# Output projection pieces, a value projection and the LayerNorm chain of the tail in another order, in an audio encoder with attention and a mixture of experts

## The edit

The plan of the filling work is another one: the value projection `v(2, 0)` goes from unit 0 to the place ahead of unit 0, and the output pieces stand nearly all between a unit's scores and the product of the unit before (`fill_a`), not behind that product (`fill_b`). For the first pair of heads ScalarE copies two of the four quadrants of the keys and VectorE two (before: three and one). On VectorE and GpSimd the LayerNorm steps of the three stacks after the last unit interleave in another order. On TensorE only the first quarter of the first expert's up projection is cut in two by token columns, the other three are made in one pass each after all stacks are there; the counts of the matmuls on zeros change.

```diff
--- before.py
+++ after.py
@@ -87,7 +87,7 @@
 
 
 WARM = (6, 1, 11, 3)
-TAIL_WARM = (3, 3, 3)
+TAIL_WARM = (2, 1, 5, 2)
 RAW_SLOTS, SPLIT_SLOTS = 4, 3
 ECOLS = KC * HIDDEN + HK * DIM
 PIECES = 4
@@ -268,12 +268,12 @@
         def qk(p, first=0, end=4):
             return ("project", [(kind, hc) for hc in (2 * p, 2 * p + 1) for kind in "qk"][first:end])
 
-        before_units = [v(0, 0), ("turn 1", 1), v(0, 1), v(1, 0), ("turn 1", 2), v(1, 1), qk(0)]
-        fill_a = {0: [v(2, 0), qk(1, 0, 1)], 1: [qk(1, 1, 3)], 2: [qk(1, 3, 4), v(2, 1)], 3: [qk(2, 0, 2)], 4: [qk(2, 2, 4)],
-                  5: [qk(3, 0, 1), ("out", 0)], 6: [qk(3, 1, 3)], 7: [qk(3, 3, 4), ("out", 1)], 8: [("out", 2), ("out", 5)],
-                  9: [], 10: [], 11: []}
-        fill_b = {0: [], 1: [], 2: [], 3: [], 4: [], 5: [], 6: [("out", 3)], 7: [("out", 4)], 8: [("out", 6)],
-                  9: [("out", 7)], 10: [("out", 8)], 11: [("out", 9)]}
+        before_units = [v(0, 0), ("turn 1", 1), v(0, 1), v(1, 0), ("turn 1", 2), v(1, 1), qk(0), v(2, 0)]
+        fill_a = {0: [qk(1, 0, 1)], 1: [qk(1, 1, 3)], 2: [qk(1, 3, 4), v(2, 1)], 3: [qk(2, 0, 2)], 4: [qk(2, 2, 4)],
+                  5: [qk(3, 0, 1), ("out", 0)], 6: [qk(3, 1, 3)], 7: [qk(3, 3, 4), ("out", 3)], 8: [("out", 1), ("out", 4)],
+                  9: [("out", 2), ("out", 6)], 10: [("out", 5), ("out", 7)], 11: [("out", 8)]}
+        fill_b = {u: [] for u in range(UNITS)}
+        fill_b[UNITS - 1] = [("out", 9)]
         plan = before_units + [it for u in range(UNITS) for it in (*fill_a[u], *fill_b[u])]
         first_unit = [ORDER.index((0, s)) for s in range(STACKS)]
         last_unit = [ORDER.index((PAIR_COUNT - 1, s)) for s in range(STACKS)]
@@ -287,6 +287,9 @@
 
         def k_count(i):
             return sum(it[0] == "k" for it in items[:i + 1])
+
+        def act_quadrants(it):
+            return Q4 - 1 if it[1] >= 2 else Q4 - 2
 
         def slot_free(engine, it):
 
@@ -744,15 +747,17 @@
 
             pe.wait_ge(gate_split, 2)
             gate(0)
-            up(0, range(HK), 0, TILE)
+            up(0, range(0, 1), 0, TILE)
             turn(1, 1, TURN_BANK[1])
+            keep_warm(TAIL_WARM[3], OUT_BANK[1])
             pe.wait_ge(out_read, STACKS)
             turn(1, 2, TURN_BANK[2])
             split_ready(STACKS + 2)
             gate(1)
             split_ready(STACKS + 3)
             gate(2)
-            up(0, range(HK), TILE, REAL)
+            up(0, range(0, 1), TILE, REAL)
+            up(0, range(1, HK))
             up(1, range(0, 2))
             turn_roots()
             up(1, range(2, HK))
@@ -854,7 +859,7 @@
                         continue
                     if it[1] == 0:
                         act.wait_ge(kbd_zero, 1)
-                    for b in range(Q4 - 1):
+                    for b in range(act_quadrants(it)):
                         rows_ = slice(32 * b, 32 * b + 32)
                         cp = act.activation(kbd[rows_, slot, :, b, :], ps[rows_, bank, 0:TOK].rearrange("p (g t) -> p g t", t=GT),
                                             ACT.Copy)
@@ -1036,8 +1041,8 @@
             ln_root(2, 0)
             ln_root(2, 1)
             ln_root(3, 0)
+            ln_root(3, 1)
             ln_root(2, 2)
-            ln_root(3, 1)
             ln_root(3, 2)
             pool.wait_ge(den_ready, 1)
             pool.tensor_tensor(gden[0:TILE, 1, :], gden[0:TILE, 0, :], power[0:TILE, 0:1].broadcast_to([TILE, STACKS]), ALU.pow)\
@@ -1160,13 +1165,16 @@
             def k_copy(steps):
 
                 for it in (it for what, some in steps if what == "project" for it in some if it[0] == "k"):
-                    i, slot, rows_ = item_at[it], it[1] % KSLOTS, slice(32 * (Q4 - 1), P)
+                    i, slot = item_at[it], it[1] % KSLOTS
                     dve.wait_ge(proj_mm, i + 1)
                     slot_free(dve, it)
                     if it[1] == 0:
                         dve.wait_ge(kbd_zero, 1)
-                    dve.tensor_copy(kbd[rows_, slot, :, Q4 - 1, :],
-                                    ps[rows_, proj_bank(i), 0:TOK].rearrange("p (g t) -> p g t", t=GT)).then_inc(k_rest, 1)
+                    for b in range(act_quadrants(it), Q4):
+                        rows_ = slice(32 * b, 32 * b + 32)
+                        cp = dve.tensor_copy(kbd[rows_, slot, :, b, :],
+                                             ps[rows_, proj_bank(i), 0:TOK].rearrange("p (g t) -> p g t", t=GT))
+                    cp.then_inc(k_rest, 1)
 
             k_copy(before_units)
             dve.wait_ge(ld_consts, 16)
@@ -1269,18 +1277,18 @@
             out_stats(1)
             out_mean(1)
             residual(0)
-            attended(UNITS - 1)
             residual_moments(0)
             centred(1)
+            attended(UNITS - 1)
+            residual(1)
+            residual_moments(1)
+            normalize(3, 0)
             out_stats(2)
             out_mean(2)
             centred(2)
-            normalize(3, 0)
-            residual(1)
-            residual_moments(1)
+            turned(1, 0, TURN_BANK[0])
             residual(2)
             residual_moments(2)
-            turned(1, 0, TURN_BANK[0])
             normalize(3, 1)
             normalize(3, 2)
             turned(1, 1, TURN_BANK[1])
```

## What the kernel has to compute

```python
h = tok(x, ...)                       # convolutions, gelu, rope, RMS norm -> (64, 5, 256)
# attention: 32 heads of 32 within each clip of 5 frames
qkv = layernorm(h) @ w_qkv
dots = einsum('bhnd,bhmd->bhnm', q, k) * scale
out = einsum('bhnm,bhmd->bhnd', softmax(dots), v) @ w_out + b_out
h = h + layernorm(out) * ln_gamma + ln_beta
# experts: 8 of them, the two best of each token, weighted
xt = layernorm(h)
top_w, top_i = top_k(softmax(xt @ Wg), 2)
h2 = square(relu(einsum('td,edh->teh', xt, W1)))
h = h + einsum('te,ted->td', combine, einsum('teh,ehd->ted', h2, W2))
```

## The kernel as it stood

| | |
|---|---|
| median of 3 runs | 178.41 us (177.68 to 179.69) |
| the profiled execution: its time, its span | 177.58 us, 175.8 us |
| mean granted TensorE clock | 0.941 |
| busy, PE / DVE / ACT / POOL | 157.3 / 100.6 / 89.9 / 75.0 us |

### Its profile

One profiled execution on the slowest core, in us unless ns is written; L12 is line 12 of the kernel. 1 busy time (PEld: TensorE's weight loads), 2 busy tenths in 40 slices (PEclk: granted clock), 3 DMA queues, 4 the chain that ended last, 5 costly groups with the idle time before them and its releaser, 6 DMA issues.

```text
span 175.8 us, 4474 instructions
## 1 busy us (share of the span) xinstructions
PE 157.3 (90%) x1720; PEld 133.1 (76%) x1723; DVE 100.6 (57%) x254; ACT 89.9 (51%) x212; POOL 75.0 (43%) x101
## 2 busy tenths in 40 slices
PE   7989998969999999966693989998979999999991
PEld 2678655857888787744561979998878999999990
DVE  2949988334767455554758115627686676573701
ACT  3682392585666455343300012748867986663601
POOL 8600034937856111245244102663478876505000
PEclk9999999999999999999579555899999999999999
DMA  5999639940000600000000000291333300000002
GB/s 153 352 354 366 241 77 375 370 137 6 0 4 14 232 4 0 4 4 4 0 4 2 0 0 0 69 343 69 107 137 115 124 0 6 0 0 0 4 0 75
DMA packets 10902, 16.47 MB, mean 94 GB/s; under 512 B 705, under 2 KB 6658, under 8 KB 10882
## 3 DMA queue, kind: packets, MB, share of 16 engines
q1 hardware_dynamic: 10592, 16.00, 26.8%
q10 hardware_dynamic: 290, 0.18, 0.3%
HBM read 15.86 MB, written 0.33 MB: 92 GB/s over the span
## 4 chain that ended last, share of the span: by engine, by line
PE 66%; DVE 11%; issue 7%; ACT 6%; DMA 5%; SPq 2%; POOL 1%; DVEq 0%; ACTq 0%
PE ps L378 15%; PE ps L379 12%; PE ps L380 12%; DMA qkv_raw<-in_w_qkv 5%; PE ps L595 5%; PE ps L715 4%; PE ps L713 4%; PE ps L712 4%; PE ps L576 4%; ACT hid_hi L925 2%; DVE qkv_hi L1087 2%; DVE qkv_lo L1092 2%; PE ps L570 1%; ACT relu L926 1%; PE ps L451 1%
## 5 line engine op out<-in xcount | busy, mean ns | idle before, releaser
L1017 POOL TENSOR_TENSOR exp_lo<-raw,exp_hi 128x512 fp32r<-128x512 f32 x28 | 36.1, 1313 | 19.1 <-ACT exp_hi L886 19.1
L378 PE MATMUL ps<-xT_hi,exp_hi 128*128 128x320 f32 (+2 forms) x72 | 24.2, 337 | 0.2
L380 PE MATMUL ps<-xT_hi,exp_lo 128*128 128x320 f32 (+2 forms) x72 | 23.6, 328 | 0.0
L379 PE MATMUL ps<-xT_lo,exp_hi 128*128 128x320 f32 (+2 forms) x72 | 23.6, 328 | 0.0
L925 ACT ACTIVATE hid_hi<-relu 128x320 fp32r<-128x320 f32 x32 | 14.9, 464 | 14.6 <-DVE relu L1342 10.5
L712 PE MATMUL ps<-hid_hi,exp_hi 128*128 128x320 f32 x64 | 20.1, 314 | 1.8 <-DVE hid_lo L1351 1.7
L713 PE MATMUL ps<-hid_lo,exp_hi 128*128 128x320 f32 x64 | 19.8, 309 | 0.0
L715 PE MATMUL ps<-hid_hi,exp_lo 128*128 128x320 f32 x64 | 19.8, 309 | 0.0
L886 ACT ACTIVATE exp_hi<-raw 128x512 fp32r<-128x512 f32 x32 | 19.5, 619 | 0.0
L1009 POOL TENSOR_TENSOR prob<-prob,ssum 128x240 f32<-128x240 f32 x12 | 7.8, 648 | 25.6 <-DVE ssum L1200 25.6
L378 PEld LDWEIGHTS ps<-xT_hi,exp_hi 128*128 128x128 f32 x72 | 15.7, 218 | 1.0 <-DVE hid_lo L1351 1.0
(11 more groups left out here) (176 smaller groups left out, 371.3 us busy)
## 6 DMA issues: line engine op xcount, KB each, us to landing
raw<-in_W SPq DMA_DIRECT2D x16, 512.0 KB, 5.8
qkv_raw<-in_w_qkv SPq DMA_DIRECT2D x6, 512.0 KB, 11.1
w_s<-in_w SPq DMA_DIRECT2D x3, 640.0 KB, 6.6
raw<-in_w_out SPq DMA_DIRECT2D x1, 1024.0 KB
rows_s<-in_rows SPq DMA_DIRECT2D x1, 384.0 KB, 10.8
xw_s<-in_xw SPq DMA_DIRECT2D x1, 256.0 KB, 3.0
xw_s<-in_xw SPq DMA_DIRECT2D x1, 224.0 KB, 3.2
consts_s<-in_consts SPq DMA_DIRECT2D x1, 170.0 KB, 10.8
```

The source lines that it names most:

```text
L378: pe.matmul(dst, w_hi, x_hi, start=(start and i == 0), stop=False)
L379: pe.matmul(dst, w_hi, x_lo, start=False, stop=False)
L380: last = pe.matmul(dst, w_lo, x_hi, start=False, stop=(stop and i == len(pairs) - 1))
L1017: pool.tensor_tensor(exp_lo[:, slot, a], raw[:, j % RAW_SLOTS, a], exp_hi[:, slot, a].bitcast(F32), ALU.subtract).then_inc(raw_low_pool, 1)
```

## Timing with the edit

Run time went down by 8.9%.

The changed kernel takes 162.89 us, the median of four runs, against 178.79 us for the kernel before beside it: ratio 0.911 (0.903 to 0.918), 15.9 us less. The forecast was 166.4 us, between 162.5 and 171. Ratios are taken over the fast executions of each kernel alone, those within 1.5% of its fastest, so they need not equal the quotient of the medians.

What follows compares the result with a forecast made beforehand. TensorE was taken to bound the kernel, except where it idles and then runs at half clock. 6.5 us by the last unit and 5.5 us in the tail gave 178.4 - 12 = 166.4 us, range 162.5 to 171.

Steps and rivals of the forecast that it cites:

- The idle time of the late units is filled: Late attention units: output pieces fill three TensorE gaps, 5.1 us of idle, removing 3.4 + 0.9 us of it.
- Up to the last probability-value product 6.5 us go: Attention units: 5.6 us of idle removed, 0.6 us taken off for waits, 1.0 us for clock and 0.5 us for filling added.
- 0.6 us for new waits: Attention units: taken off the 5.6 us of removed idle, for waits that appear when the units run closer.
- 1.0 us on the clock: Last unit: with the gaps full, the drop to half clock at 83 us should not come, 1.0 us.
- 0.5 us on less filling in the last unit: Last attention unit: shorter filling saves 0.5 us.
- were to give 1.3 us: Ahead of the first scores: six value-projection matmuls fill the 1.44 us key-copy wait, shorter ScalarE copy hidden; 1.3 us of idle removed.
- The tail gives 5.5 us: Behind the last unit: 5.5 us taken for the uncut up projection, the LayerNorm chain and the faster clock.
- 3.9 us of it to the uncut quarters of the up projection: Tail: 18 of 24 matmuls of 120 columns join full-width passes, 0.21 us each, 3.9 us less at half clock.
- the 3.5 us put on it: Tail: if five filling matmuls keep the clock up, gate and up projection run near twice as fast, another 3.5 us.
- The prediction's three prices for the tail: Tail: 3.9 us for the uncut up projection, about 1 us for the LayerNorm chain, 3.5 us for the clock.
- The LayerNorm chain gains about 1 us for the first stack and nothing for the last: Tail: the LayerNorm chain gains about 1 us for its first stack and nothing for its last.
- The rival: Units wait on VectorE, GpSimd, ScalarE beyond the gaps' gain; wide matmuls all at half clock: 181 us; slower given 0.02.

## Review

### Why the prediction was right, and which of its terms were mis-sized

The 15.9 us have two causes of nearly equal size that add up: moved work that fills idle TensorE in the attention units, and a tail (all between the last unit and the experts) that runs at full clock with a shorter LayerNorm chain. With the new order of the units alone the kernel takes 0.943 of its time before, and with the new tail alone 0.937. In the traces the units lose 6.7 to 7.4 us and the tail 8.4 us, and the expert stage behind them stays at 62.6 us. In the units 1.7 us of it is the clock (up to 3.4 us where the clock fell earlier). In the tail about half is the clock, 4.3 us with matmuls on zeros alone; 2.1 us go with the new LayerNorm order up to the first transposed copy; 1.1 us is the up projection, of which three quarters are no longer made in two passes. The last 0.9 us is not told apart; with zeros alone the last stage of the tail still ran at 0.77, so some of it may be clock too.

The forecast of 12 us less was short by 3.9 us: by the traces 0.9 us in the units and 2.9 us in the tail. The time stands near the fast end of the range.

1. *The idle time of the late units is filled.* Right. TensorE waited 5.1 us in three gaps for the attention's low parts and 1.44 us for the first keys; 0.8 us and nothing of these are left. It is the moved work that counts: matmuls on zeros in the same gaps left units 9 and 10 at 8.19 us (8.18 before), the moved output pieces brought them to 6.84 to 7.33 us.

2. *Up to the last probability-value product 6.5 us go.* Near: with the new units alone it was 7.4 us. The prediction took off 0.6 us for new waits and put 1.0 us on the clock and 0.5 us on less filling in the last unit. From its scores to its product the last unit went from 6.44 to 4.77 us, 1.7 us, and zeros in the gaps gave the same 4.77 us, so that part is the clock's. At the start it was less than forecast: the value projection moved ahead of the first unit and the key copies shared two and two were to give 1.3 us, and units 0 to 5 went from 21.85 to 20.87 us, 1.0 us; no run tells these two apart.

3. *The tail gives 5.5 us.* This is the mis-sized term: it gave 8.4 us, and its parts were priced wrongly. The prediction gave 3.9 us of it to the uncut quarters of the up projection, 18 matmuls at 0.21 us (which makes 3.8). That is their price at half clock, and the new tail runs at full clock: with all four quarters made in two passes again in the changed kernel the tail was 1.1 us longer, and still at full clock. Nor are the 18 saved whole: the passes that take them in grow from 200 to 320 columns, and these started 0.15 us apart in place of 0.11 at full clock (0.27 in place of 0.21 at half clock). By these starts 18 times (0.11 + 0.11 - 0.15) us is an estimate of 1.3 us, near the 1.1 us measured. The clock was worth more than the 3.5 us put on it: with the old order and passes and only zeros in the tail's idle time, the first copy to the turned roots (the transposed roots of the experts' weights) went from 16.6 to 12.2 us, 4.3 us, at a granted clock of 1.00 and 0.77. Two terms overlapped, work saved at the slow price and the slow price itself. The prediction's three prices for the tail, 3.9, 1 and 3.5 us, add up to the 8.4 us that were measured, but that is luck, as each of them was off; it took 5.5 of them without saying what it discounted.

4. *The LayerNorm chain gains about 1 us for the first stack and nothing for the last.* The first was short: from the last product to the first transposed copy it was 6.9 to 7.2 us in every run with the old order (with zeros in the tail too, 6.95), and 4.4 to 4.9 us in every run with the new one, 2.1 us. Of these 1.0 us is the input of the first turn, which starts 3.11 us behind the last product in place of 4.13, and 1.1 us the copy of its output, which starts 1.39 us behind that input in place of 2.49, since VectorE does fewer steps of the other stacks between them. The order was not undone by itself; the counts of zeros went with it. For the last stack "nothing" was near: its input starts 7.38 us behind the last product, before 7.75 us.

5. *The rival: denser units wait on the other engines for more than the gaps gave, and the wide matmuls of the up projection all run at half clock.* The waits did not come to that: 0.3 us is new ahead of the product of unit 0, 0.3 us ahead of the last product and 0.8 us ahead of the last output piece, against 5.7 us of idle taken away. The half clock came in one profile, with most of the wide passes 0.27 us apart, and that execution took 168.24 us.

What the clock followed is seen in the kernel before (windows: stretch, length, busy by engine, granted clock, DMA share, GB/s):

```profile
92.00:95.00 3.00, 1.42 (x11) 0.91 (x9) 2.26 (x7) 0.29 (x1) 1.29 (x3) 1.00 0.00 0
95.00:97.00 2.00, 0.58 (x5) 0.30 (x3) 1.85 (x7) 0.08 (x1) 1.41 (x4) 1.00 0.01 4
```

TensorE was busy 1.42 us of 3.00 and 0.58 us of 2.00, and right behind, from 96.64 us on, the granted clock was 0.53. In the changed tail it was busy 3.77 of 4.90 us and 3.53 of 4.19 us, and stayed at 1.00. The Trainium skill, page "TensorE: Matmul & The Clock Gate", section "Part 1: The HAM clock gate (the "warmup" mystery)", states that the throttled clock is the default and activity releases it. These two traces agree, 0.53 behind the idle stretch and 1.00 behind the busy one. But in one profile of the changed kernel TensorE was as busy, 4.01 of 4.91 us and 3.53 of 4.18 us, and the clock fell in the gate and up projection all the same; the last copy to the turned roots then took 9.03 us in place of 6.04. What tipped that one is open.

### What to carry to other kernels

Where a stage both idles and runs at half clock, price the work that is taken out of it at the clock it will have afterwards, and give the clock a term of its own; here 18 matmuls looked like 3.9 us and were 1.1 us. Count also what the work costs where it goes. Fill a gap with work that is due anyway if there is any: zeros gave back 1.7 us in the units, the moved work 7.4 us with these 1.7 in it. Where nothing is due, zeros in the idle time are worth a trial, 4.3 us in this tail.

### What the runs showed of the hardware that was not expected

The clock fell behind idle time that was never long in one piece: in units 9 and 10 no gap was over 1.7 us and TensorE was busy 4.77 of 8.18 us, and the granted clock of the last unit was 0.52. When it falls varies from run to run: with the units as before, units 9 and 10 took 8.18, 9.44 and 10.19 us in three traces, at clocks of 1.00, 0.82 and 0.66. At half clock passes of 120 columns and passes of 200 columns both started 0.21 us apart, with the weight loads busy 2.00 of 2.00 us in the first of them; at full clock both started 0.11 us apart. Passes of 320 columns started 0.27 and 0.15 us apart, so two passes of 120 and 200 columns cost more than one of 320 at either clock.
